# Feed-forward activation moved behind the next unit's probability copies, z transposed one step ahead, residual norms restaged, implied TensorE waits left out

## The chip, the cores and the metric

One core of a Trainium2 chip runs the whole program. The metric is the device time of one execution in microseconds (us); the time before is the median of three. Every engine (TensorE or PE, VectorE or DVE, ScalarE or ACT, GpSimd or POOL, and SyncE or SP, which issues the DMAs) works through its own instructions strictly in the order in which they are written, and the engines wait for each other through semaphores.

## The reference

Four blocks follow each other, each as `x = x + layernorm(block(layernorm(x)))`: a selective scan, local attention with a feed-forward part (two layers), a Mamba-2 block, and a mixture of experts. The change concerns the second block, the end of the first and the beginning of the third: the residual norms around the second.

```python
x = x + _layernorm(_L0_attn_ref(_layernorm(x), ...))     # the scan; its output is y below
x = x + _layernorm(_L0_ffn_ref(_layernorm(x), ...))      # the stage of the change
...
def _layer(x, wqkv, qs, ksc, wo, lg, lb, w1, b1, w2, b2):      # twice
    q, k, v = to_heads(split(shift_token(x) @ wqkv, 3))        # 8 heads of 64
    q = l2norm(q) * qs
    k = l2norm(k) * ksc
    q, k = rotary_xpos(q, k)
    o = local_attention(q, k, v)       # windows of 64, each sees itself and the one ahead of it
    x = x + o @ wo
    h = shift_token(x)
    h = (h - mean(h)) / sqrt(var(h) + 1e-05) * lg + lb
    a, g = split(h @ w1 + b1, 2)       # 341 columns each
    return x + (a * gelu(g)) @ w2 + b2
```

The tokens are 8 sequences of 512, each token a row of 128 numbers. `shift_token` takes the second half of a token's numbers from the token ahead of it.

## The kernel before

**Tiles and turns.** The stage is the function `stage1`. A unit is one tile of 128 tokens with all 8 heads, and four units are a sequence. One sequence in one layer is a turn: 16 turns (2 layers x 8 sequences) of 4 units, 64 units in all. All data stay in SBUF.

**Steps.** Each engine has a loop `for k in range(...)` over the same steps; `n, j = divmod(k, 4)` gives turn and step. In step k an engine does, in the order in which its loop is written, its part for units of different age: probabilities and outputs of unit k, the transposed output of unit k - 1, scores and softmax of unit k + 1, the normalised q and k of unit k + 2, and the projection of unit k + 3. "Step 0" to "step 3" below is the value of j. Feed-forward work of earlier turns and the residual norms stand in fixed places between them. Nothing but this order and the semaphores decides when something runs.

**One unit.** PE transposes z into `psF` (`transpose_z`, L732 to L741) once a turn, and ACT copies it in two halves to `hT`, the second one token further on, which is the token shift (`copy_z`, L955 and L957). PE projects (`project`, L742 to L755, three matmuls into `psA`). ACT squares q and k (L911), DVE rotates them (L1087 to L1089), copies v (L1106), sums the squares (L1095) and clips the sums (L1100). ACT makes the inverse norms in two small activations (`inverse_norms`, L916 and L918, into `rc`). POOL adds the halves of the rotation (L1022, L1025) and scales k by its inverse norm (`scale_k`, L1031, from `ck` and `rc` into `krn`). PE transposes q and k (`transpose_qk`, L795 to L808: q first, then k) and ACT copies them (L940, L942). PE lays down the mask by two matmuls and adds the scores (`scores`, L757 to L779, mask at L767). DVE takes the row maximum in two halves (`row_max`, L1112 and L1114), ACT the exponentials (L925, four for each half). PE transposes the probabilities (L792, two blocks of four), ACT copies them in two halves (L932), and PE makes the outputs (`outputs`, L810 to L822, in two blocks, one for each half). DVE divides by the softmax sum (L1122 and L1123), PE transposes that (`transpose_output`, L780 to L787), and ACT copies it (L949).

**Feed-forward part.** DVE's `norm` (L1144) and PE's `transpose_normed` come ahead of ACT's `scale_normed` (L964, in step 2), which scales into `fnT`. Three up chunks follow on PE (`up_chunk`, L842 to L853, in steps 3, 3 and 0), each taken from `psT` by DVE (value, L1154) and ACT (gate, L970). Then ACT does the Gelu of 1536 columns (`gelu`, L974), with a load of its table ahead of it and one of the table for exponential and logarithm behind it (L191). DVE multiplies value by Gelu (`apply_gates`, L1159, in step 1), and PE multiplies by w2 (`down`, L860 to L868, also in step 1). Turn 0 and turn 1 have no activation: the one that stands in turn n belongs to turn n - 2.

**Residual norms.** There are 16: eight on entry (of the scan's output y, with x added, then a second norm of that x, which gives z), eight on exit. Each has two parts, y and x. A part is DVE's statistics (L1165 to L1169; `add_residual` at L1179 adds the residual ahead of those of the x part), POOL's power and offset (`inverse_deviation`, L1048 and L1049) and ACT's scaling (`scale_rows`, L980, four activations, at the end of a step). Both parts share `nmean`, `nvar`, `nrstd` and `noff`. They are placed by these lines:

```python
NORMS, EARLY, LATE = 2 * BATCH, -2 * TILES, UNITS + 3 * TILES
at_step = lambda e, i: (TILES * (e - 2) if e < BATCH else TILES * (e + 3)) + i
```

So norm e has its y statistics at the end of step 0 of turn e - 2 on entry (e + 3 on exit), power and scaling of y in step 1, residual and x statistics in step 2, power and scaling of x in step 3.

**PE's waits.** `project` waits for up to seven semaphores, `outputs` for five, `scores` for two besides those for the buffers, one after the other; several are implied by others (the q copies, for instance, are ahead of the k copies on ACT).

## Time and profile before

| | |
|---|---|
| median of three executions | 1741.45 us (1739.39 to 1744.4) |
| the profiled execution, its own time | 1741.87 us |
| its span, first to last instruction | 1740.1 us |
| mean granted TensorE clock, share of full speed | 0.882 |
| busy shares | PE 76%, DVE 69%, ACT 57%, POOL 41% |
| the stage of the change, projections to last turn | 348 to 1190 us |

Busy shares are means over stages with different limits. The times of rows in the timeline are microseconds from the start of the span. The page of the profile has further parts: shares of 40 slices, DMA queues, the chain that ended last, the costliest groups and the DMA issues.

### The profile page before, as it was taken

To read this page: it belongs to the slowest core of one execution; us is meant where nothing else is said; L and a number is where in the kernel's file an instruction comes from. 1 tells how busy PE (TensorE), PEld (TensorE's weight loads), DVE (VectorE), ACT (ScalarE), POOL (GpSimd) and SP (SyncE) were. 2 spreads that over 40 slices of the span, in tenths; PEclk is the share of its full clock that TensorE was granted. 3 is DMA by queue.
4 is the path that set the end of the run, shared out by engine and by line. 5 is a ranking of instruction groups with operands and counts; after the bars stand their busy time and mean duration, and the time that the engine had idled before them with its cause. 6 is when DMAs were issued, how large, how long until landed. Compare 5 with 4: busy or idle time off the path is not lost. (4 is left out here: it accounts for less than half of the span.)

```text
span 1740.1 us, 31201 instructions
## 1 busy us (share of the span) xinstructions
PE 1325.4 (76%) x9851; PEld 891.3 (51%) x9851; DVE 1201.6 (69%) x3201; ACT 993.7 (57%) x2258; POOL 712.7 (41%) x782
## 2 busy tenths in 40 slices
PE   2378878577888888889999888885399999450984
PEld 1134444235565555566666556553256666340873
DVE  5788888457787778777767888774467878630673
ACT  4755555347677777676676777773334454540551
POOL 1367787533333333333323333331112223345465
PEclk9667676879999999999999999998679999855997
DMA  2000000200111101101110110110005010003210
GB/s 56 1 0 1 1 1 1 100 16 23 29 23 26 26 18 24 29 23 29 23 29 18 25 29 23 23 26 21 0 25 150 16 31 16 16 16 106 79 54 15
DMA packets 44498, 50.81 MB, mean 29 GB/s; under 512 B 21026, under 2 KB 32164, under 8 KB 44211
## 3 DMA queue, kind: packets, MB, share of 16 engines
q1 hardware_dynamic: 41554, 42.48, 9.5%
q0 software_dynamic: 2784, 6.35, 1.1%
q8 instruction: 83, 1.36, 0.3%
q14 instruction: 77, 0.62, 0.1%
HBM read 17.15 MB, written 11.97 MB: 17 GB/s over the span
## 5 line engine op out<-in xcount | busy, mean ns | idle before, releaser
L925 ACT ACTIVATE a_prob<-a_psS,a_nmax,a_rc 128x128 f32<-128x128 f32 x512 | 192.7, 457 | 137.5 <-DVE a_nmax L1114 135.6
L755 PE MATMUL a_psA<-s_wqkv,a_hT 128*128 128x512 f32 x384 | 188.0, 627 | 24.4 <-issue 23.0
L1022 POOL TENSOR_TENSOR a_qr<-a_cq,a_sq_rot 128x512 f32<-128x512 f32 x64 | 81.5, 1273 | 296.3 <-DVE a_sq_rot L1089 296.3
L1112 DVE TENSOR_REDUCE a_mraw<-a_psS 128x4 f32<-128x512 f32 x128 | 87.7, 685 | 77.7 <-PE a_psS L775 75.9
L820 PE MATMUL a_psA<-a_v_skew,a_probT 128*64 128x65 f32 x1024 | 86.5, 228 | 51.7 <-issue 49.7
L755 PEld LDWEIGHTS a_psA<-s_wqkv,a_hT 128*128 128x128 f32 x384 | 70.4, 196 | 102.5 <-issue 100.7
L399 POOL TENSOR_TENSOR s_root<-s_ss,con_sb 128x4 f32<-128x4 f32 x104 | 104.8, 1008 | 32.5 <-DVE s_ss L356 28.8
L1025 POOL TENSOR_TENSOR a_ck<-a_ck,a_sk_rot 128x512 f32<-128x512 f32 x64 | 81.7, 1277 | 75.3 <-DVE a_sk_rot L1089 75.3
L492 PE MATMUL s_psY<-s_hC,con_sb 128*128 128x320 f32 x208 | 110.7, 637 | 1.2 <-POOL s_hC L406 1.2
L1031 POOL TENSOR_TENSOR a_krn<-a_ck,a_rc 128x512 f32<-128x512 f32 x64 | 66.8, 1044 | 106.4 <-issue 93.0
L820 PEld LDWEIGHTS a_psA<-a_v_skew,a_probT 128*64 128x64 f32 x1024 | 70.4, 139 | 76.3 <-issue 76.3
L446 ACT COPY s_Cs<-s_psC 128x320 f32<-128x320 f32 x104 | 44.3, 426 | 107.8 <-POOL s_hC L406 92.1
L853 PE MATMUL a_psT<-a_fnT,s_up 128*128 128x512 f32 x192 | 96.1, 624 | 12.5 <-issue 8.5
L406 POOL TENSOR_TENSOR s_hC<-s_Cs,s_h 128x320 f32<-128x320 f32 x104 | 85.3, 823 | 32.7 <-DVE s_sq L351 31.7
L386 DVE TENSOR_TENSOR_SCAN s_h<-s_dA,s_dBx 128x352 f32<-128x352 f32 x104 | 93.3, 897 | 3.8 <-DVE s_dBx L381 0.2
L474 PE MATMUL s_psS<-s_sq,w_norm_ones 128*128 128x36 f32 x208 | 53.3, 348 | 52.6 <-DVE s_sq L351 52.2
L474 PEld LDWEIGHTS s_psS<-s_sq,w_norm_ones 128*128 128x128 f32 x208 | 43.7, 258 | 92.5 <-DVE s_sq L351 89.9
L820 PE MATMUL a_psA<-a_v,a_probT 128*64 128x65 f32 x1024 | 88.3, 230 | 0.0
L932 ACT COPY a_probT<-a_psS 128x512 f32<-128x512 f32 x128 | 69.5, 605 | 23.4 <-PE a_psS L792 23.2
L1154 DVE TENSOR_SCALAR a_hid<-a_psT,s_up 128x512 f32<-128x512 f32 x48 | 36.0, 750 | 66.2 <-PE a_psT L853 66.2
L1095 DVE TENSOR_REDUCE a_ss<-a_sq 128x8 f32<-128x512 f32 x128 | 81.2, 676 | 0.0
L1471 ACT ACTIVATE s_E<-s_psE 128x512 f32<-128x512 f32 x32 | 19.1, 597 | 104.2 <-PE s_psE L1389 104.1
(304 smaller groups left out, 3859.8 us busy)
## 6 DMA issues: line engine op xcount, KB each, us to landing
a_v_skew<-a_v SPq DMA_DIRECT2D x112, 130.0 KB, 2.3
by_expert<-s_pad SPq DMA_DIRECT2D x1, 5050.5 KB, 21.3
e_blk<-by_expert SPq DMA_DIRECT2D x39, 129.5 KB, 2.1
s_wts<-ew SPq DMA_DIRECT2D x8, 515.0 KB, 4.1
a_ft<-y_tok SPq DMA_DIRECT2D x16, 128.0 KB
a_ft<-y_tok SPq DMA_DIRECT2D x16, 127.0 KB
s_wqkv<-wqkv SPq DMA_DIRECT2D x1, 1536.0 KB, 9.5
s_Cs<-s_xc SPq DMA_DIRECT2D x8, 128.0 KB, 2.2
```

The lines of the kernel that those rows point to most:

```text
L386: step(dve, dve.tensor_tensor_scan(half(h[:, q, c, :], i), half(dA[:, c, :], i), half(dBx[:, q, c, :], i), 0.0, ALU.mult, ALU.add), S.h, m ...
L399: pool.tensor_tensor(root[:, i, :], ss[:, i, :], con["mhalf"][:, 0:HALF_B], ALU.pow).then_inc(S.root, 1)
L406: pool.tensor_tensor(by_chunk(hC[:, n, :]), by_chunk(Cs[:, n, :]), state_of(h[:, g % 2, :, :], n, 0), ALU.mult).then_inc(S.hC, 1)
L474: pe.matmul(psS[:, i, 0:(N + 1) * HALF_B], w["norm_ones"], flat(sq[:, i, :, :]), start=True, stop=True).then_inc(S.ones, 1)
L492: pe.matmul(psY[:, g % 2, 0:GW], con["ident"], hC[:, n, :], start=False, stop=n == N - 1).then_inc(S.Y, 1)
L755: pe.matmul(psA[:, i, :], h, w["wqkv"][:, layer(n), i, :], start=True, stop=True).then_inc(sem, 1)
L820: last = pe.matmul(psA[q:q + WINDOW, r, p * DV:(p + 1) * DV], probT[:, r, p, q:q + WINDOW], (v_skew, v)[half][:, j, 2 * p + r, :], start=T ...
L853: last = pe.matmul(psT[:, g, :], up_of(n)[:, first:first + P], fnT[:, :], start=True, stop=True)
L925: last = act.activation(prob[:, r, p, :], psS[:, r, p * P:(p + 1) * P], ACT.Exp, bias=nmax[:, r, p:p + 1], scale=rc[:, k % 4, h:h + 1])
L1022: pool.tensor_tensor(qr[:, :], cq[:, :], sq_rot[:, :], ALU.add).then_inc(S.qr, 1)
L1025: pool.tensor_tensor(ck[:, :], ck[:, :], sk_rot[:, :], ALU.add).then_inc(S.kr, 1)
L1112: step(dve, dve.tensor_reduce(mraw[:, r, :], psS[:, r, :].rearrange("p (h c) -> p h c", h=PAIRS), AX.X, ALU.max, negate=True), S.mraw, 2 * ...
```

## The change

Four edits, all in `stage1`:

1. **Activation.** `gelu` for turn n - 2 stood at the end of ACT's step 0, behind the squares. It now stands in step 1, behind both copies of the probabilities and ahead of the copy of the output.
2. **z transposed.** `transpose_z` (PE) and `copy_z` (ACT) of turn n + 1 stood in step 1 and now stand in step 0, on PE behind the third up chunk, on ACT behind the third gate copy. `hT` has two halves, used by turns in alternation.
3. **Norms.** The parts are placed one by one: y at steps 0, 2, 2 (DVE, POOL, ACT) of turn e - 3 on entry or e + 3 on exit, x at steps 3, 4, 5 from the same turn's start, which is its step 3 and steps 0 and 1 of the next. The first three have places of their own. The small buffers of the two parts are apart. In all there are as many norms and instructions as before; the x part's scaling reads x and writes z or xn as before.
4. **PE's waits.** Those that others imply are left out: `project` keeps four of seven at the most, `scores` one, for unit 0 alone, besides those for the buffers, `outputs` two of five; `transpose_qk`, `up_chunk`, `transpose_normed`, `down` and `transpose_output` lose one or two each. `project_out` has one more, for the copies of z of the turn after the next.

The diff, cut to its core:

```diff
-        hT = sb("hT", [P, SEQ + 1])
+        hT = sb("hT", [P, 2, SEQ + 1])
...
-        nmean, ndiff, nvar, nrstd, noff = (sb(n, [P, TILES]) for n in ("nmean", "ndiff", "nvar", "nrstd", "noff"))
+        nmean, ndiff, nvar, nrstd, noff = (sb(n, [P, 2, TILES]) for n in ("nmean", "ndiff", "nvar", "nrstd", "noff"))
...
-        NORMS, EARLY, LATE = 2 * BATCH, -2 * TILES, UNITS + 3 * TILES
-        at_step = lambda e, i: (TILES * (e - 2) if e < BATCH else TILES * (e + 3)) + i
+        NORMS, EARLY, LATE = 2 * BATCH, -3 * TILES, UNITS + 4 * TILES
+        first_steps = {0: (-12, -11, -11, -10, -9, -9), 1: (-8, -6, -6, -3, -2, -1), 2: (-2, -1, -1, 0, 1, 1)}
+        def norm_steps(e):
+            t = TILES * (e - 3) if e < BATCH else TILES * (e + 3)
+            return first_steps.get(e, tuple(t + d for d in (0, 2, 2, 3, 4, 5)))
...
             def project(k):
                 n, j = divmod(k, TILES)
-                pe.wait_ge(S.hT, n + 1)
+                if j == 0:
+                    pe.wait_ge(S.hT, n + 1)
...
                 at_least(pe, S.o, k - 2)
-                at_least(pe, S.rot_q, k)
+                at_least(pe, S.rot_k, k)
                 at_least(pe, S.sq_q, k)
-                at_least(pe, S.rot_k, k)
-                at_least(pe, S.sq_k, k)
-                at_least(pe, S.v, k)
-                h = hT[:, j * P:(j + 1) * P]
+                h = hT[:, n % 2, j * P:(j + 1) * P]
...
             def scores(k):
-                pe.wait_ge(S.qT, k + 1)
-                pe.wait_ge(S.kT, k + 1)
+                    pe.wait_ge(S.kT, 1)
...
             def outputs(k, r):
-                pe.wait_ge(S.v, k + 1)
-                pe.wait_ge(skew[j], (n + 1) * (32 if j else 16))
+                if r == 0:
+                    pe.wait_ge(skew[j], (n + 1) * (32 if j else 16))
+                else:
+                    pe.wait_ge(S.rot_k, min(k + 3, UNITS))
                 pe.wait_ge(PT[r], k + 1)
-                for sem in ((S.rot_q, S.sq_q), (S.rot_k, S.sq_k))[r]:
-                    pe.wait_ge(sem, min(k + 3, UNITS))
...
@@ PE's loop
-                if j == 1 and is_turn(n + 1):
+                if j == 0 and is_turn(n + 1):
                     transpose_z(n + 1)
@@ ACT's loop
                     copy_probabilities(k, 0)
                     copy_probabilities(k, 1)
+                if j == 1 and is_turn(n - 2):
+                    gelu(n - 2)
                 if is_unit(k - 1):
                     copy_output(k - 1)
                 if is_unit(k + 2):
                     inverse_norms(k + 2)
                 if j == 0 and is_turn(n - 2):
                     gate_chunk(n - 2, 2)
-                if j == 1 and is_turn(n + 1):
+                if j == 0 and is_turn(n + 1):
                     copy_z(n + 1)
...
                 if is_unit(k + 3):
                     squares(k + 3)
-                if j == 0 and is_turn(n - 2):
-                    gelu(n - 2)
...
-                for e in norms_at(k, 1):
-                    scale_rows(2 * e, rows(e), rows(e), S.ny)
-                for e in norms_at(k, 3):
-                    scale_rows(2 * e + 1, of_seq(z if e < BATCH else xn, e), of_seq(x, e), S.nx)
+                for f in norms_at(k, 2):
+                    scale_rows(f)
```

The order of instructions says more of edits 1 to 3 than these lines. First ACT, from the end of step 0 into step 1 of a turn without a norm, before and now (`a_sq` squares, `a_gl` gate and Gelu, `a_probT` transposed probabilities, `a_oT` transposed output, `a_rr` and `a_rc` inverse norms, `a_hT` transposed z, `a_prob` exponentials):

```order
L911 ACTIVATE a_sq<-a_psA 128x512 x2
L974 ACT_TABLE_LOAD
L974 ACTIVATE a_gl<-a_gl 128x1536
L191 ACT_TABLE_LOAD
L932 COPY a_probT<-a_psS 128x512 x2
L949 COPY a_oT<-a_psF 128x4x128
L916 ACTIVATE a_rr<-a_ss 128x16
L918 ACTIVATE a_rc<-a_rr 128x16
L955 COPY a_hT<-a_psF 64x512
L957 COPY a_hT<-a_psF 64x512
L925 ACTIVATE a_prob<-a_psS,a_nmax,a_rc 128x128 x8
```

```order
L912 ACTIVATE a_sq<-a_psA 128x512 x2
L933 COPY a_probT<-a_psS 128x512 x2
L975 ACT_TABLE_LOAD
L975 ACTIVATE a_gl<-a_gl 128x1536
L191 ACT_TABLE_LOAD
L950 COPY a_oT<-a_psF 128x4x128
L917 ACTIVATE a_rr<-a_ss 128x16
L919 ACTIVATE a_rc<-a_rr 128x16
L926 ACTIVATE a_prob<-a_psS,a_nmax,a_rc 128x128 x8
```

The Gelu with its two loads has changed places with the copies of the probabilities, and now stands ahead of the output's copy and the inverse norms; the two copies of z are gone from here.

Second, ACT at the end of step 2 and the start of step 3 in a turn with an entry norm, before and now (`a_kT` transposed k, `a_fnT` the feed-forward input, `y_tok` the scan's output):

```order
L942 COPY a_kT<-a_psT 128x4x128
L911 ACTIVATE a_sq<-a_psA 128x512 x2
L964 ACTIVATE a_fnT<-a_psT,s_up 128x512
L932 COPY a_probT<-a_psS 128x512 x2
L949 COPY a_oT<-a_psF 128x4x128
```

```order
L943 COPY a_kT<-a_psT 128x4x128
L912 ACTIVATE a_sq<-a_psA 128x512 x2
L965 ACTIVATE a_fnT<-a_psT,s_up 128x512
L984 ACTIVATE y_tok<-y_tok,a_noff,a_nrstd 128x128 x4
L933 COPY a_probT<-a_psS 128x512 x2
L950 COPY a_oT<-a_psF 128x4x128
```

The y part's scaling has come in ahead of the copies of the probabilities.

Third, DVE at the end of step 0 of turn 0, behind the clip of unit 3, before and now (`a_nstats`, `a_nmean`, `a_ndiff`, `a_nvar` statistics of a norm, `a_mraw` the row maximum):

```order
L1100 TENSOR_SCALAR a_ss<-a_ss 128x16
L1165 BN_STATS a_nstats<-y_tok 128x6 x4
L102 TENSOR_TENSOR a_nmean<-a_nstats 128x4
L104 TENSOR_TENSOR a_ndiff<-a_nstats 128x4
```

```order
L1101 TENSOR_SCALAR a_ss<-a_ss 128x16
L1180 TENSOR_TENSOR x_tok<-x_tok,y_tok 128x512
L1166 BN_STATS a_nstats<-x_tok 128x6 x4
L102 TENSOR_TENSOR a_nmean<-a_nstats 128x4
L104 TENSOR_TENSOR a_ndiff<-a_nstats 128x4
L106 TENSOR_TENSOR a_nvar<-a_nstats 128x4
L108 TENSOR_SCALAR a_nmean<-a_nmean 128x4
L110 SCALAR_TENSOR_TENSOR a_ndiff<-a_ndiff 128x4
L111 SCALAR_TENSOR_TENSOR a_nvar<-a_nvar,a_ndiff 128x4
L1170 TENSOR_SCALAR a_nvar<-a_nvar 128x4
L1166 BN_STATS a_nstats<-y_tok 128x6 x4
L102 TENSOR_TENSOR a_nmean<-a_nstats 128x4
```

The x part of norm 2 now stands there as well, ahead of a y part.

## Rows read from the trace of the kernel before

**Rows 1.** The page's part 1: busy us (share of the span) xinstructions of each engine.

```profile
PE 1325.4 (76%) x9851; PEld 891.3 (51%) x9851; DVE 1201.6 (69%) x3201; ACT 993.7 (57%) x2258; POOL 712.7 (41%) x782
```

**Rows 2.** Timeline of DVE, starts of turns 10, 11, 12: start us, duration us, what.

```profile
892.54 0.69 DVE L1123 TENSOR_TENSOR a_o<-a_psA,a_rinv 128x512 f32<-128x512 f32 x1
...
943.01 0.69 DVE L1123 TENSOR_TENSOR a_o<-a_psA,a_rinv 128x512 f32<-128x512 f32 x1
...
995.33 0.69 DVE L1123 TENSOR_TENSOR a_o<-a_psA,a_rinv 128x512 f32<-128x512 f32 x1
```

**Rows 3.** Waits of ACT, 340 to 1200 us: us, times, mean length of a wait.

```profile
ACT a_prob L925 <- DVE a_nmax L1114: 135.6, 113, 4.4
```

**Rows 4.** Timeline of ACT, turn 11; in brackets idle before and what ended it.

```profile
948.01 1.28 ACT L974 ACT_TABLE_LOAD   x1
949.30 1.49 ACT L974 ACTIVATE a_gl<-a_gl 128x1536 f32<-128x1536 f32 x1
...
952.10 1.07 ACT L932 COPY a_probT<-a_psS 128x512 f32<-128x512 f32 x2
...
953.81 0.22 ACT L918 ACTIVATE a_rc<-a_rr 128x16 f32<-128x16 f32 x1
...
956.88 1.51 ACT L925 ACTIVATE a_prob<-a_psS,a_nmax,a_rc 128x128 f32<-128x128 f32 x4 [1.21 <-DVE a_nmax L1114]
...
964.51 1.07 ACT L932 COPY a_probT<-a_psS 128x512 f32<-128x512 f32 x2 [0.84 <-PE a_psS L792]
...
973.98 0.83 ACT L964 ACTIVATE a_fnT<-a_psT,s_up 128x512 f32<-128x512 f32 x1
```

**Rows 5.** Timeline of PE, turn 11.

```profile
943.80 2.81 PE L755 MATMUL a_psA<-s_wqkv,a_hT 128*128 128x512 f32 x6 [0.28 <-issue]
...
950.02 1.04 PE L792 MATMUL a_psS<-con_sb,a_prob 128*128 128x128 f32 x8
951.18 0.63 PE L786 MATMUL a_psF<-con_sb,a_o 128*128 128x128 f32 x4
...
953.81 0.63 PE L739 MATMUL a_psF<-con_sb,y_tok 128*128 128x128 f32 x4 [0.23 <-ACT a_oT L949]
954.27 0.59 PE L767 MATMUL a_psS<-s_mask,s_ident 128*128 128x512 bf16 x2
...
961.12 2.92 PE L866 MATMUL a_psT<-s_w,a_hid 128*128 128x128 f32 x24 [0.48 <-issue]
963.87 1.04 PE L792 MATMUL a_psS<-con_sb,a_prob 128*128 128x128 f32 x8
...
965.30 0.25 PE L820 MATMUL a_psA<-a_v_skew,a_probT 128*64 128x65 f32 x1
```

**Rows 6.** Timeline of DVE, turn 11: row maxima of steps 0 and 1, product of value and Gelu.

```profile
955.95 0.69 DVE L1112 TENSOR_REDUCE a_mraw<-a_psS 128x4 f32<-128x512 f32 x1 [2.84 <-PE a_psS L775]
...
958.43 1.76 DVE L1159 TENSOR_TENSOR a_hid<-a_hid,a_gl 128x1536 f32<-128x1536 f32 x1
...
967.61 0.69 DVE L1112 TENSOR_REDUCE a_mraw<-a_psS 128x4 f32<-128x512 f32 x1
```

**Rows 7.** POOL's power of the norms, 340 to 1260 us (min/median/max ns), and timeline, stage's end.

```profile
L1048 POOL TENSOR_TENSOR a_nrstd<-a_nvar,con_sb x31: 1007/1019/2456, 344.6 to 1246.5; 128x4 f32<-128x4 f32 x31
```

```profile
1197.00 1.76 DVE L1159 TENSOR_TENSOR a_hid<-a_hid,a_gl 128x1536 f32<-128x1536 f32 x1
1197.17 2.46 POOL L1048 TENSOR_TENSOR a_nrstd<-a_nvar,con_sb 128x4 f32<-128x4 f32 x1 [13.12 <-DVE a_nvar L1169]
```

**Rows 8.** Timeline, entry of the stage: first hT copy, last scaling ahead of the probability copies, row maximum.

```profile
348.85 0.58 ACT L955 COPY a_hT<-a_psF 64x512 f32<-64x512 f32 x1 [1.26 <-PE a_psF L739]
...
378.21 1.71 ACT L980 ACTIVATE y_tok<-x_tok,a_noff,a_nrstd 128x128 f32<-128x128 f32 x4
...
396.21 0.69 DVE L1112 TENSOR_REDUCE a_mraw<-a_psS 128x4 f32<-128x512 f32 x1
```

**Rows 9.** PE's projection line in the whole trace: count, min/median/max ns.

```profile
L755 PE MATMUL a_psA<-s_wqkv,a_hT x384: 592/592/1222, 350.1 to 1155.3; 128*128 128x512 f32 x192
```

More of the change, by code:

```diff
@@ L782, in transpose_output @@
                 at_least(pe, S.oT, k)
[L783 to L784 removed]
+                if k % TILES == 0:
+                    at_least(pe, S.z_att, k // TILES)
+                if k == 0:
+                    pe.wait_ge(S.hT, 2)
                 for p in range(PAIRS):
@@ L802, in transpose_qk @@
                     chunk_taken(n - 1, 0)
-                for bank, src, made, taken, sem in ((0, qr, S.qr, S.qT, S.qt), (1, krn, S.krn, S.kT, S.kt)):
+                for bank, src, made, sem in ((0, qr, S.qr, S.qt), (1, krn, S.krn, S.kt)):
                     pe.wait_ge(made, k + 1)
-                    at_least(pe, taken, k)
                     for p in range(PAIRS):
@@ L836, in transpose_normed @@
                 pe.wait_ge(S.qT, min((n + 1) * TILES + 5, UNITS))
-                at_least(pe, S.value, n * KH)
                 for j in range(TILES):
@@ L842, in up_chunk @@
             def up_chunk(n, c):
-                pe.wait_ge(S.fnT, n + 1)
-                ahead = min((n + 1) * TILES + (5, 6, 6)[c], UNITS)
-                pe.wait_ge(S.qT, ahead)
-                pe.wait_ge(S.kT, ahead)
+                pe.wait_ge(S.kT, min((n + 1) * TILES + (5, 6, 6)[c], UNITS))
                 if c:
@@ L849, in up_chunk @@
                 else:
+                    pe.wait_ge(S.fnT, n + 1)
                     at_least(pe, S.z_ffn, n)
@@ L862, in down @@
                 pe.wait_ge(S.kT, min((n + 2) * TILES + 4, UNITS))
-                pe.wait_ge(S.gate, (n + 1) * KH)
                 for j in range(TILES):
@@ L870, in _ @@
             pe.wait_ge(S.edges, 5)
-            for k in range(-AHEAD, UNITS + 2 * TILES):
+            for k in range(-AHEAD - 1, UNITS + 2 * TILES):
                 n, j = divmod(k, TILES)
@@ L975, in gelu, with scale_rows @@
                 load_ln_exp(nc, act)
-            def scale_rows(f, dst, src, sem):
+            def scale_rows(f):
+                e, second = divmod(f, 2)
+                src = of_seq(x, e) if second else rows(e)
+                dst = of_seq(xn, e) if second and e >= BATCH else rows(e)
                 act.wait_ge(S.noff, f + 1)
                 for j in range(TILES):
-                    last = act.activation(dst[:, j, :], src[:, j, :], ACT.Identity, bias=noff[:, j:j + 1], scale=nrstd[:, j:j + 1])
-                last.then_inc(sem, 1)
+                    last = act.activation(dst[:, j, :], src[:, j, :], ACT.Identity, bias=noff[:, second, j:j + 1], scale=nrstd[:, second, j:j + 1])
+                last.then_inc((S.ny, S.nx)[second], 1)
             load_ln_exp(nc, act)
@@ L1046, in inverse_deviation @@
                 pool.wait_ge(S.nveps, f + 1)
-                at_least(pool, (S.nx, S.ny)[second], e + second)
-                step(pool, pool.tensor_tensor(nrstd[:, :], nvar[:, :], con["mhalf"][:, 0:TILES], ALU.pow), S.nrs, f + 1)
-                pool.tensor_tensor(noff[:, :], nmean[:, :], nrstd[:, :], ALU.mult).then_inc(S.noff, 1)
+                at_least(pool, (S.ny, S.nx)[second], e)
+                i = second
+                step(pool, pool.tensor_tensor(nrstd[:, i, :], nvar[:, i, :], con["mhalf"][:, 0:TILES], ALU.pow), S.nrs, f + 1)
+                pool.tensor_tensor(noff[:, i, :], nmean[:, i, :], nrstd[:, i, :], ALU.mult).then_inc(S.noff, 1)
             for k in range(EARLY, LATE):
@@ L1054, in _ @@
                     scale_k(k + 2)
-                for e in norms_at(k, 1):
-                    inverse_deviation(2 * e)
-                for e in norms_at(k, 3):
-                    inverse_deviation(2 * e + 1)
+                for f in norms_at(k, 1):
+                    inverse_deviation(f)
                 if k == EARLY + 1:
@@ L1220, in _ @@
                     value_chunk(n - 1, 1)
-                for e in norms_at(k, 0):
-                    output_statistics(e)
+                for f in norms_at(k, 0):
+                    (output_statistics, add_residual)[f % 2](f // 2)
                 if k == EARLY:
                     edges()
-                for e in norms_at(k, 2):
-                    add_residual(e)
 def layout1(a, np):
```

21 lines of the change are left out of this document (10 added, 11 removed).

## The prediction

> **What bounds the kernel now.** First the page's shares [rows 1]: no engine is full, and nearly half of the span, 348 to 1190 us, is the stage that the diff touches. Its waits come next [rows 3]: over it ACT waits 135.6 us for the row maxima, 113 times. So the stage is a ring, not a full engine: row maximum (DVE), exponentials (ACT), transposes of the probabilities (PE), their copies (ACT), first outputs and next scores (PE), next row maximum. A delay anywhere on the ring is paid whole.
>
> The length of a turn (four units, steps 0 to 3) is read from one DVE line of the timeline, the division by the softmax sum, which runs once a unit. From 892.54 to 943.01 a turn without residual norms takes 50.47 us, from 943.01 to 995.33 one with a norm 52.32 [rows 2]. The difference, 1.85 us, I split into some 1.5 of ACT's scaling of the x part in step 3 (four such activations take about 1.7 [rows 8]) and some 0.35 of DVE's statistics in step 2. Ten turns (1 to 5 and 11 to 15) have a norm.
>
> In the interval from step 0 to step 1 ACT is the bound: behind the squares stand table load, Gelu, table load (948.01 to 952.10), though the transposes of the probabilities had begun at 950.02. One step later, where nothing is in the way, the copies follow such a start by 964.51 - 963.87 = 0.64 us. The copies then wait until 952.10, PE's z transposes until 953.81, and the next row maximum comes at 955.95 [rows 4 to 6].
>
> For the entry of the stage three rows are enough: what stands ahead of the first hT copy, of the first probability copies, and of the row maximum of unit 2 [rows 8].
>
> **The change, part by part, for turn 11.**
>
> *Activation moved.* The first copy can start at 950.02 + 0.64 = 950.66, 1.44 earlier. PE's outputs can follow at about 951.65 (the o transposes at 951.18 wait for z and take 0.46, as the z ones at 953.81 do), and from first output to row maximum are 965.30 to 967.61 = 2.31 us: 953.96, 2.0 earlier than 955.95 [rows 5, 6]. But the Gelu with its two loads, 952.10 - 948.01 = 4.09 us, now stands behind the copies: 950.66 + 1.07 + 4.09 = 955.8. The o copy and the two small inverse-norm steps (in the present order they start with the copies' end and end at 953.81 + 0.22, 0.86 later) bring that to about 956.8. The exponentials cannot start before, and they start at 956.88 now [rows 4]. The 2.0 us are lost again: term 0.
>
> *What is queued behind.* The inverse norms now come out at 956.8 instead of 954.0. POOL's scaling of k waits for them, PE's second half of the q/k transposes for that, and the projection is queued behind on PE. Undisturbed it would be free: k scaled by 957.9, transposes 0.46, projection at 958.4 and over by 961.2, when the down projection starts anyway (961.12) [rows 5]. But DVE's product of value and Gelu keeps its distance to the row maximum, 958.43 - 955.95 = 2.48, so it runs from 956.44 to 958.2 [rows 6], across POOL's start at 956.9. In the present order POOL has nothing for it there. What happens when it has is shown at the stage's end: a POOL power of 4 columns, 1.02 us at the median of 31, starts 0.17 us behind such a product and takes 2.46, ending 0.87 behind the product's end [rows 7]. So k is scaled at 958.2 + 1.0 = 959.2, the projection starts at 959.65, is over at 962.4, and the down projection, the next transposes and row maximum come 1.3 us late. Bounds for this kernel's POOL operation, which the trace never shows there: 0 (POOL comes first, or is not held) and the whole product, 1.76. I take 1.3, from the 0.87 behind the product plus the start-up. Fourteen activations lie in the ring: 14 x 1.3 = **+18.2**.
>
> The Trainium skill's page GPSIMD Engine Reference (summary table) says that GpSimd shares its SBUF interfaces with VectorE and contends with VectorE instructions that have two SBUF inputs. By that rule the product, with two SBUF inputs, is of the kind that blocks, and its new neighbour pays; the trace agrees in the 2.46 us. Without such a rule the two would run side by side and the sum would be 18.2 lower.
>
> *z transposed in step 0.* Taking it out of the interval 0 to 1 gives nothing, since ACT bounds it. Behind the last up chunk, in a PE block that leads straight to the scores, it costs 953.81 to 954.27 = 0.46 [rows 5]: 14 x 0.46 = 6.4, less 0.8 in turn 1, where no activation stands in the interval 0 to 1 and taking the transposes out does pay: **+5.6**. ACT's two hT copies (about 0.6 us each [rows 8]) cost nothing: they stand where ACT waits for the row maximum, behind the last gate copy. If that cover were gone they would cost up to 1.2 a turn.
>
> *Norms.* The x part's scaling leaves step 3 for step 1, under the down projection, and its statistics leave step 2: -1.85 x 10. The y part's scaling leaves step 1, where it was hidden so, for step 2, behind the fnT activation and ahead of the copies. At 973.98 that activation ends at 974.81 with the transposes long begun, so ACT bounds there: +1.5 in nine turns. The last turn gains 1 less, being followed by no further unit. -18.5 + 13.5 + 1 = **-4.0**. The doubled buffers only cut waits.
>
> *PE waits left out.* The first output starts at 965.30, the first of the two copies (together 964.51 to 965.58, so about 0.6 each) ends near 965.1: 0.2 us [rows 4, 5]. The projection starts 0.1 us behind the division (943.01 + 0.69 = 943.70, PE at 943.80) [rows 2, 5]. Where PE has work in hand the waits cost nothing: the mask matmuls follow the four z transposes after 0.46 us, 0.11 each as inside a block, with three waits between [rows 5]. Worth between 0 and those latencies whole; I take 0.06 at three outputs and 0.05 once, 0.25 a turn: **-3.7**.
>
> *Entry.* One scaling more stands ahead of the first hT copy, which had 1.26 idle; between 0.4 and 1.7, taken 1.1. Ahead of the first probability copies are two scalings instead of one, the present one with the squares before it and the copies behind it at once: +1.6 [rows 8]. z of turn 1 in the step before: +0.8. DVE does x statistics of norm 2 and y statistics of norm 3 in one step, and the row maximum at 396.21 starts already as statistics end, without idle [rows 8]: +2.8 (3.1 us of work, 0.3 covered). Later steps give back 0.9. **+5.4**. The drain at the end: -0.3 (one buffer wait of POOL less, one DVE step more).
>
> **Sum:** 0 + 18.2 + 5.6 - 4.0 - 3.7 + 5.4 - 0.3 = +21.2. The sum is made against the profiled execution, 1741.87 us (span 1740.1), which is 0.4 above the median of 1741.45: 1763.
>
> **Rivals.**
>
> *No collision.* If POOL comes first, by 0.4 us or more either way of my two start times, the product is held 1 us instead, and its successor on DVE has that long: the 18.2 go. +3.0, 1745. For it: the margin is only 0.4. Against: all terms of both start times come from regular rows. It decides where the k scaling starts relative to the product.
>
> *Faster.* As the last, and the PE waits are worth the whole start latency. Each unit then saves 0.15 at the output and 0.05 at the projection, 64 x 0.2 = 12.8 instead of 3.7: 1741.9 + 3.0 - 9.1 = 1736, or below where norms fit better. It decides from a gap under 0.1 us between first copy and first output. For it: the gaps are there in every step, three of five waits go. Against: the packed blocks.
>
> *A drain at each table load.* Now the Gelu starts 949.30 - 948.01 = 1.29 us behind the start of its load, which is the load's own 1.28 [rows 4], and no drain shows. With 1.38 more at each load in the new place, 28 loads in the ring, +38.6: 1802. The Trainium skill's page ScalarE: Activation LUTs (What ACT_TABLE_LOAD costs) has a switch at about 1283 ns plus about 1380 ns of drain; the trace agrees with the first number alone.
>
> *A colder entry.* The longer stalls of the entry could leave PE at its slow pace for some steps more; a projection matmul takes 0.59 us at the median and up to 1.22 [rows 9]. Three steps with a whole projection at that pace, 6 x 0.45 us more each (2.8 us becomes 5.5 at most), are +8: 1771. Against: the first steps run so now already.
>
> **Chances.** Forecast 0.55, with a range of its own from 1755 to 1770; no collision 0.20; faster 0.15; drain 0.03; colder entry 0.07. About 0.3% (5 us) is what a measurement of this kernel can tell from no change. Faster 0.15; same 0.15 (most of "no collision"); slower 0.70. The range of 1738 to 1770 leaves out most of "faster", the drain and half of the colder entry. The bounds of the collision, 0 and 24.6, and of the waits lie in it.
>
> **What the profile would show.** Right: the k scaling of step 1 above 2 us on POOL while DVE's product runs; the down projection about 1.3 us later behind its step's exponentials; the exponentials of steps 0 and 1 as far apart as now; ACT's y scaling ahead of the step 2 copies with PE idle 2 us before the outputs; step 3 about 1.0 shorter. Turns: about 53.5 with a norm (52.32 + 1.3 + 0.46 - 0.35 - 0.25), 52.0 without. Wrong: a k scaling of 1.04 us there, or turns under 50.5; then the collision or the wait term failed. The entry is wrong if the row maximum now at 396.21 comes less than 4 us later.

## The result: slower by 76.7 us, three and a half times what was forecast

The changed kernel takes 1818.36 us at the median (1816.51 to 1819.84) where the kernel before takes 1741.69 in the same session: ratio 1.0415, 95% interval 1.0376 to 1.0453. The forecast was 1763 with a range of 1738 to 1770. The sign was right, the size was not, and no rival named it.

The page's part 1 of the changed kernel, and the line of the projection in its part 5, now and in the kernel before (busy us, mean ns; then idle time before, and what ended it):

```profile
PE 1378.7 (76%) x9787; PEld 926.7 (51%) x9851; DVE 1211.1 (67%) x3201; ACT 989.8 (54%) x2258; POOL 726.2 (40%) x782
L759 PE MATMUL a_psA<-s_wqkv,a_hT 128*128 128x512 f32 x384 | 218.5, 714 | 18.4 <-DVE a_o L1124 11.5
L755 PE MATMUL a_psA<-s_wqkv,a_hT 128*128 128x512 f32 x384 | 188.0, 627 | 24.4 <-issue 23.0
```

The same work keeps PE busy for 53 us more than in [rows 1]. Nothing was added to PE, so it worked more slowly: a projection matmul takes 714 ns in the mean instead of 627. This is the first thing that the page says, and it is no wait.

Next, the division by the softmax sum, as in [rows 2], from the start of turn 10 to that of turn 11 (timeline of DVE):

```profile
934.64 0.69 DVE L1124 TENSOR_TENSOR a_o<-a_psA,a_rinv 128x512 f32<-128x512 f32 x1
946.64 0.69 DVE L1124 TENSOR_TENSOR a_o<-a_psA,a_rinv 128x512 f32<-128x512 f32 x1
964.73 0.69 DVE L1124 TENSOR_TENSOR a_o<-a_psA,a_rinv 128x512 f32<-128x512 f32 x1
976.18 0.69 DVE L1124 TENSOR_TENSOR a_o<-a_psA,a_rinv 128x512 f32<-128x512 f32 x1
989.24 0.69 DVE L1124 TENSOR_TENSOR a_o<-a_psA,a_rinv 128x512 f32<-128x512 f32 x1
```

The turn takes 54.6 us instead of 50.5. The first interval is 12.0 us where it was 14.0, the second 18.1 where it was 12.1. So the change did win what it was made of, and lost three times as much one step later. The table below has the four intervals of turn 10 (no norm) and turn 12 (with a norm) for every kernel of this study; each number is the difference of two such starts.

```
kernel                        turn 10                  turn 12
before                    14.0 12.1 11.5 12.8      14.0 12.1 11.9 14.3
after                     12.0 18.1 11.4 13.1      12.0 17.8 15.4 13.1
e1_activation_back        13.2 12.1 11.5 13.1      13.2 12.1 15.5 13.1
e2_activation_alone       18.2 12.1 11.5 12.8      18.8 12.1 11.9 14.3
e3_activation_behind_norms 12.0 15.3 11.5 13.1     12.0 15.0 14.6 13.1
e4_pe_filled              12.0 15.2 11.5 13.1      12.0 15.2 13.8 13.1
e5_norms_alone            14.0 12.1 11.5 12.8      14.0 12.1 15.5 12.9
e6_waits_alone            14.0 12.1 11.5 12.6      14.0 12.1 11.9 14.2
e7_z_alone                13.3 12.1 11.5 13.2      13.3 12.1 11.9 14.7
e8_one_input              12.0 14.4 11.5 13.0      12.0 14.4 13.8 13.1
e9_z_and_waits            13.2 12.2 11.4 13.1      13.2 12.1 11.9 14.5
e10_new_order             12.0 13.6 12.3 13.1      12.0 13.5 11.9 14.5
e11_norms_filled          14.0 12.1 11.5 12.8      14.0 12.1 13.9 12.8
e12_statistics_inside     12.0 13.4 11.8 13.1      12.0 13.3 11.9 14.5
```

Summed over all intervals of the stage, the changed kernel's trace is 71.3 us longer: -27.5 in step 0, +78.3 in step 1, +24.9 in step 2 and -9.0 in step 3 of turns 2 to 15, and +4.7 in turns 0 and 1. The first division comes 2.0 later. The rest of the program differs by up to 15 us from one profiled execution to another, whatever the kernel, so intervals of the stage are compared here and whole times only by their ratios.

**Step 1 of turn 10 in the changed kernel.** Timeline of ACT, DVE and POOL, then of PE, from the transposes of the probabilities (PE, 941.63) on:

```profile
942.27 1.07 ACT L933 COPY a_probT<-a_psS 128x512 f32<-128x512 f32 x2 [2.66 <-PE a_psS L797]
943.36 1.28 ACT L975 ACT_TABLE_LOAD   x1
944.66 1.48 ACT L975 ACTIVATE a_gl<-a_gl 128x1536 f32<-128x1536 f32 x1
...
948.19 0.22 ACT L919 ACTIVATE a_rc<-a_rr 128x16 f32<-128x16 f32 x1
948.31 2.88 ACT L926 ACTIVATE a_prob<-a_psS,a_nmax,a_rc 128x128 f32<-128x128 f32 x8
...
945.56 0.69 DVE L1113 TENSOR_REDUCE a_mraw<-a_psS 128x4 f32<-128x512 f32 x1 [3.01 <-PE a_psS L778]
948.04 1.76 DVE L1160 TENSOR_TENSOR a_hid<-a_hid,a_gl 128x1536 f32<-128x1536 f32 x1
948.53 2.17 POOL L1033 TENSOR_TENSOR a_krn<-a_ck,a_rc 128x512 f32<-128x512 f32 x1 [6.62 <-issue]
```

```profile
941.63 1.04 PE L797 MATMUL a_psS<-con_sb,a_prob 128*128 128x128 f32 x8
...
946.06 0.66 PE L811 MATMUL a_psT<-con_sb,a_qr 128*128 128x128 f32 x4
950.76 1.11 PE L811 MATMUL a_psT<-con_sb,a_krn 128*128 128x128 f32 x4 [4.04 <-POOL a_krn L1033]
951.66 5.23 PE L759 MATMUL a_psA<-s_wqkv,a_hT 128*128 128x512 f32 x6
956.73 2.84 PE L867 MATMUL a_psT<-s_w,a_hid 128*128 128x128 f32 x24
```

Measured from the transposes, the row maximum comes 3.9 us behind, the product 6.4, POOL's scaling of k 6.9, and it ends 9.1 behind, all as worked out. Then read the bracket: PE was idle for 4.04 us between its q and its k transposes. The k transposes take 1.11 us instead of the q ones' 0.66, and the projection 5.23 instead of 2.81 [rows 5]; in the other turns from 2 to 14 it takes 4.77 to 5.23, behind the same gap. The busy times by stretch of the same core have the cause in their column PEclk (the granted clock):

```profile
core 0: us, PE busy (x) PEld busy (x) DVE busy (x) ACT busy (x) POOL busy (x), PEclk, DMA share, GB/s
942.70:946.70 4.00, 3.84 (x73) 2.88 (x74) 1.07 (x4) 3.95 (x5) 0.00 (x0) 1.00 0.21 45
946.70:950.80 4.10, 0.06 (x2) 0.05 (x1) 3.06 (x4) 4.06 (x12) 2.17 (x1) 0.88 0.08 18
950.80:951.70 0.90, 0.90 (x5) 0.90 (x6) 0.00 (x0) 0.86 (x3) 0.00 (x0) 0.50 0.08 18
951.70:957.00 5.30, 5.30 (x10) 2.26 (x10) 1.42 (x4) 1.67 (x3) 1.27 (x1) 0.53 0.23 52
957.00:959.60 2.60, 2.60 (x25) 2.60 (x25) 2.60 (x6) 0.00 (x0) 0.64 (x1) 1.00 0.22 51
```

In the idle stretch the clock falls from 1.00 to 0.50 (2.4 to 1.2 GHz): the 0.88 is its mean there. It comes back with the projection almost over. All of turns 2 to 14 have a step 1 of 17.6 us or more. The Trainium skill's page TensorE: Matmul & The Clock Gate (section HAM oscillation) describes such a loop: a wait in each round brings the clock down, so that each round begins at the lower one. By that rule the gap is paid twice, once as idle time and once in the work behind it; the trace agrees, 13 rounds of 13. The gap follows from the prediction's own terms, which do not ask what it does to PE.

**Step 2 of turn 12.** PE's first output and the first up chunk behind it, with ACT's scaling of the y part ahead (timelines):

```profile
1083.95 1.68 ACT L984 ACTIVATE y_tok<-y_tok,a_noff,a_nrstd 128x128 f32<-128x128 f32 x4
1085.49 1.10 ACT L933 COPY a_probT<-a_psS 128x512 f32<-128x512 f32 x2
...
1086.25 0.24 PE L824 MATMUL a_psA<-a_v_skew,a_probT 128*64 128x65 f32 x1 [2.19 <-ACT a_probT L933]
...
1087.25 3.23 PE L855 MATMUL a_psT<-a_fnT,s_up 128*128 128x512 f32 x4
```

Busy times by stretch, columns as above:

```profile
1084.00:1086.20 2.20, 0.06 (x1) 0.00 (x0) 1.76 (x5) 2.20 (x7) 1.27 (x1) 1.00 0.52 118
1086.50:1089.00 2.50, 2.50 (x17) 1.47 (x15) 0.00 (x0) 0.91 (x4) 1.04 (x1) 0.50 0.02 7
```

The scaling costs its 1.5 us as forecast. The up chunk takes 3.23 us where it takes 1.98 at the full clock (see e11): the same thing again, behind a gap of only 2.19 us. Here the clock is still at 1.00 in the gap and at 0.50 in the work right behind it.

### The profile page after: what moved, and what is told of

Its sections match the earlier page's. It is cut to its first block and busy times, and to the rows that moved or that the text cites. A ratio compares the mean times of both kernels' runs of the same rounds, so it can differ in the third digit from the quotient of the medians.

```text
span 1818.0 us, 30626 instructions
## 1 busy us (share of the span) xinstructions
PE 1378.7 (76%) x9787; PEld 926.7 (51%) x9851; DVE 1211.1 (67%) x3201; ACT 989.8 (54%) x2258; POOL 726.2 (40%) x782
## 5 line engine op out<-in xcount | busy, mean ns | idle before, releaser
L759 PE MATMUL a_psA<-s_wqkv,a_hT 128*128 128x512 f32 x384 | 218.5, 714 | 18.4 <-DVE a_o L1124 11.5
L1033 POOL TENSOR_TENSOR a_krn<-a_ck,a_rc 128x512 f32<-128x512 f32 x64 | 82.4, 1287 | 140.2 <-issue 132.8
L759 PEld LDWEIGHTS a_psA<-s_wqkv,a_hT 128*128 128x128 f32 x384 | 81.6, 227 | 110.0 <-issue 85.0
L855 PE MATMUL a_psT<-a_fnT,s_up 128*128 128x512 f32 x192 | 106.6, 682 | 10.1 <-ACT a_kT L943 6.3
L811 PE MATMUL a_psT<-con_sb,a_krn 128*128 128x128 f32 x256 | 47.0, 314 | 68.8 <-POOL a_krn L1033 68.8
L912 ACT ACTIVATE a_sq<-a_psA 128x512 f32<-128x512 f32 x128 | 71.4, 628 | 44.1 <-PE a_psA L759 44.1
L1088 DVE TENSOR_TENSOR a_cq<-a_psA,s_rot_tab 128x512 f32<-128x512 f32 x64 | 44.1, 689 | 73.0 <-PE a_psA L759 73.0
```

Source lines behind the costliest of these rows:

```text
L759: pe.matmul(psA[:, i, :], h, w["wqkv"][:, layer(n), i, :], start=True, stop=True).then_inc(sem, 1)
L855: last = pe.matmul(psT[:, g, :], up_of(n)[:, first:first + P], fnT[:, :], start=True, stop=True)
L1033: pool.tensor_tensor(heads(krn[:, :]), heads(ck[:, :]), spread(rc[:, k % 4, HEADS:2 * HEADS], 2, DH), ALU.mult).then_inc(S.krn, 1)
```

## The experiments

Theory A, formed on these rows: both losses are PE's clock, which falls in a gap that the new order opens; the rest is the collision on POOL at the size forecast. Theory B: the loss lies elsewhere in the change. Shares below are ratios to the kernel before, with 95% intervals, and intervals are those of the table.

**e1, the activation put back.**

```diff
@@ ACT's loop of the changed kernel
-                if j == 1 and is_turn(n - 2):
-                    gelu(n - 2)
...
                     squares(k + 3)
+                if j == 0 and is_turn(n - 2):
+                    gelu(n - 2)
```

> The changed kernel with the activation (and its two table loads) put back to the end of ACT's step 0; all else of the change stays. Theory A (the activation ahead of the inverse norms holds POOL's scaling of k, PE is idle some 4 us between the q and the k transposes of step 1, and the projection behind the gap then runs at the lower clock, 5.2 us instead of 2.8): intervals of the division by the softmax sum back to 14.0 and 12.1 in steps 0 and 1, 14 times 4.0 less, so about 1762. Theory B (the loss comes from PE's missing waits, from z in step 0 or from the norms): little moves, above 1795.

Measured 1753.38, ratio 1.0024 [1.0004, 1.0045]. The step 1 interval is 12.1 in every turn with a projection. Step 0 is 13.2 and not 14.0, which no term had: see e7. Put against the change's 1.0415, the place of the activation costs 3.9%, 68 us of 76.7. Theory B falls for these 68.

**e2, the activation alone.** The same two hunks the other way round, in the kernel before.

> The kernel before with the activation alone moved behind the copies of the probabilities of step 1; z transposes, norms and waits as before. Theory A: PE is idle between q and k transposes here too, though the z transposes stand in that gap and cut it in two. If the clock falls all the same, 14 times 4.0 more, about 1797; if the cut is enough to keep it, only the collision's 1.3 is left, about 1760. Theory B: within 10 us of 1741.

Measured 1804.03, ratio 1.0319 [1.0280, 1.0358]: near the higher figure of 1797, but by another path. The intervals lengthen in step 0, not in step 1. Timeline of PE and ACT:

```profile
937.66 0.63 PE L786 MATMUL a_psF<-con_sb,a_o 128*128 128x128 f32 x4
943.04 0.63 PE L739 MATMUL a_psF<-con_sb,y_tok 128*128 128x128 f32 x4 [4.14 <-ACT a_oT L949]
944.40 1.99 PE L775 MATMUL a_psS<-a_kT,a_qT 64*64 64x128 f32 x32
...
939.52 1.48 ACT L974 ACTIVATE a_gl<-a_gl 128x1536 f32<-128x1536 f32 x1
942.31 0.59 ACT L949 COPY a_oT<-a_psF 128x512 f32<-128x512 f32 x1
```

The z transposes need the bank that the output's copy empties, and that copy now stands behind the Gelu. So PE is idle 4.14 us in front of the z transposes, and the scores behind them take 1.99 us instead of 1.10, at a granted clock of 0.50. The changed kernel, with z in step 0, has no such gap there; the two edits belong together. The expectation that z would cut the gap in two was wrong: z is itself what waits.

**e3, the activation behind the inverse norms.**

```diff
@@ ACT's loop of the changed kernel
-                if j == 1 and is_turn(n - 2):
-                    gelu(n - 2)
                 if is_unit(k - 1):
                     copy_output(k - 1)
                 if is_unit(k + 2):
                     inverse_norms(k + 2)
+                if j == 1 and is_turn(n - 2):
+                    gelu(n - 2)
```

> The changed kernel with the activation still in step 1 but behind the output's copy and the inverse norms, ahead of the exponentials. Theory A: POOL scales k from about 3.3 us behind the transposes of the probabilities instead of 6.9, beside no product, PE's gap closes, projection 2.8 us; the product of value and Gelu still starts 6.4 behind, so the down projection can start about 8.4 behind instead of 15.3, and the step 1 interval falls under 12.1: between 1725 and 1745. Theory B: above 1795.

Measured 1775.26, ratio 1.0149 [1.0108, 1.0191]. The first gap closes as expected: POOL scales k in 1.04 us, the projection takes 2.81. But a new one opens, and the forecast of 1725 to 1745 failed on it. Timeline of PE:

```profile
920.95 2.81 PE L759 MATMUL a_psA<-s_wqkv,a_hT 128*128 128x512 f32 x6 [0.28 <-issue]
925.95 4.54 PE L867 MATMUL a_psT<-s_w,a_hid 128*128 128x128 f32 x24 [2.19 <-ACT a_kT L943]
```

The down projection writes the bank from which ACT copies k, and that copy stands behind eight exponentials. After 2.19 us idle it takes 4.54 us instead of 2.92 [rows 5], with the clock at 0.50. Not every time: in two of the turns from 2 to 14 the same gap is followed by 2.92 us. There step 1 takes 13.6 us instead of 15.0 to 15.3, still more than the 12.1 of the kernel before, so the gap costs by itself too.

**e4, PE kept at work in the gap.**

```diff
@@ transpose_qk of the changed kernel
                 for bank, src, made, sem in ((0, qr, S.qr, S.qt), (1, krn, S.krn, S.kt)):
+                    if bank == 1 and j == 1 and is_turn(n - 2):
+                        for i in range(FILL):     # 30
+                            pe.transpose(psT[:, 1, 0:P], con["ident"], con["ident"])
                     pe.wait_ge(made, k + 1)
```

> The changed kernel with 30 transposes of the identity put between the q and the k transposes of step 1 in the 14 turns with an activation; their result is overwritten by the k transposes at once. They take about 3.5 of the 4.1 us in which PE is idle. Theory A: the granted clock stays at 1.0 and the projection takes 2.8 us, so 14 times 2.4 less, about 1784. Rival C (the projection is slow for another reason than the clock, or PE's added work costs as much as it saves): 1815 or more.

Measured 1771.43, ratio 1.0136 [1.0098, 1.0174]. Work that nobody uses makes the kernel 2.8% faster than the change without it, 49 us by the ratios (39 to 58 with their intervals). Timeline of PE, POOL and DVE, and the stretch from the k transposes to the projection's end (columns as above):

```profile
921.28 3.44 PE L812 MATMUL a_psT<-con_sb 128*128 128x128 f32 x30
925.48 0.66 PE L815 MATMUL a_psT<-con_sb,a_krn 128*128 128x128 f32 x4 [0.76 <-POOL a_krn L1037]
925.98 2.74 PE L760 MATMUL a_psA<-s_wqkv,a_hT 128*128 128x512 f32 x6
...
923.25 2.18 POOL L1037 TENSOR_TENSOR a_krn<-a_ck,a_rc 128x512 f32<-128x512 f32 x1 [6.61 <-issue]
...
922.77 1.76 DVE L1164 TENSOR_TENSOR a_hid<-a_hid,a_gl 128x1536 f32<-128x1536 f32 x1
...
925.48:928.70 3.22, 3.22 (x12) 1.78 (x13) 1.35 (x3) 2.20 (x6) 0.23 (x1) 1.00 0.40 91
```

Nothing that waits has changed: POOL's scaling still takes 2.18 us. The k transposes take 0.66 instead of 1.11 and the projection 2.74 instead of 5.23, together 2.9, and step 1 is 15.2 instead of 18.1, 2.9 again. The clock is now at 1.00. This is the experiment that shows the clock to be the cause. By the intervals of all turns its part is smaller than by the ratios: the stage is 39 us shorter than in the changed kernel, 35.4 of them in steps 0 and 1. With it out of the way, steps 0 and 1 together take 27.2 where the kernel before takes 26.1, and e1, with the activation in its old place and z in its new one, 25.3.

**e8, the product with one SBUF input**, on top of e4. The value factor of the feed-forward part is left out, the DVE instruction stays in its place:

```diff
-                dve.tensor_tensor(hid[:, :, :], hid[:, :, :], gl[:, :, :], ALU.mult).then_inc(S.hid, 1)
+                dve.tensor_scalar(hid[:, :, :], gl[:, :, :], 1.0, None, ALU.mult).then_inc(S.hid, 1)
```

> The changed kernel with the 30 filling transposes, and with the product of value and Gelu replaced by a tensor_scalar that reads the Gelu alone: the value factor of the feed-forward part is left out. If DVE's two SBUF inputs are what holds POOL, the k scaling of step 1 takes 1.04 us instead of 2.17 and a turn is 1.2 shorter, 16 us less than with the product. If any DVE instruction on 1536 columns holds it, it still ends behind DVE's.

Measured 1760.89, ratio 1.0112 [1.0097, 1.0126]. Timelines of POOL and DVE:

```profile
919.74 1.37 POOL L1037 TENSOR_TENSOR a_krn<-a_ck,a_rc 128x512 f32<-128x512 f32 x1 [6.62 <-issue]
...
919.25 0.96 DVE L1164 TENSOR_SCALAR a_hid<-a_gl 128x1536 f32<-128x1536 f32 x1
```

The instruction with one input takes 0.96 us instead of 1.76, and POOL still ends 0.90 behind its end, as it does behind the product (925.43 - 924.53 = 0.90). So one input holds POOL as well; what shrinks is the length of the hold, by 0.8, and step 1 with it, from 15.2 to 14.4. The whole times do not separate the two (1.0136 and 1.0112, with intervals that overlap); the intervals of step 1 do, in all 13 turns. The answer to the question asked is the second one. The Trainium skill's page SBUF — State Buffer (section Who interferes with whom) says that GpSimd can be locked out both by VectorE instructions with two SBUF inputs and by `tensor_scalar` and copies in a mode that uses the shared ports; both runs agree with it. The reading in the prediction, that two inputs are what matters, was too narrow.

**e5, the norms alone**: the new table of places, the parts' buffers apart, all else as before.

> The kernel before with the new places of the norms' parts and the buffers of the two parts apart, nothing else of the change. Theory A: the y scaling ahead of the probability copies of step 2 lets PE idle some 2 us, the outputs and the first up chunk behind it run at the lower clock (up chunk 3.3 us instead of 2.0), so step 2 of a turn with a norm takes about 15.4 instead of 11.9 and step 3 about 13.0 instead of 14.3: 9 times 2.2 and some 4 at the entry, 1746 plus 24 = 1770. As predicted before (each scaling at its own 1.5 only): within 5 us of the kernel before.

Measured 1756.12, ratio 1.0102 [1.0081, 1.0122], 18 us; the prediction's own terms for norms and entry, -4.0 and +5.4, would have given 1.4, and theory A's 24 were too many. The intervals of step 2 sum to 25.1 us more and those of step 3 to 11.9 less in turns 2 to 15. Theory A had nine times 3.5 more in step 2. The trace has that in six turns; in turn 11 the up chunk came at the full clock and the step is only 2.0 longer, and so is that of turn 15.

**e11, the norms alone, PE kept at work.**

```diff
@@ PE's loop, ahead of the first outputs
+                if j == 3 and is_turn(n - 1) and norms_at(k - 1, 2):
+                    pe.wait_ge(S.kT, min(n * TILES + 5, UNITS))
+                    at_least(pe, S.z_ffn, n - 1)
+                    for i in range(18):
+                        pe.transpose(psT[:, 1, 0:P], con["ident"], con["ident"])
```

> The kernel with the norms' new places alone, and 18 transposes of the identity on PE ahead of the outputs of step 3 where ACT scales a y part; the up chunk overwrites them. Theory A: PE keeps its clock, the up chunk behind takes 2.0 instead of 3.3 us, the interval is 13.9 instead of 15.5, some 8 times 1.6 less than the 1756 of the norms alone: about 1743. Rival: the loss is ACT's place in the order alone and it stays at 1756 or grows.

Measured 1750.16, ratio 1.0016 [0.9996, 1.0036], 0.9% or 15 us less than e5 (10 to 20 with the intervals; 11 by the stage's intervals in the traces). The interval goes from 15.5 to 13.9. The up chunk ahead and after (timelines of PE, e5 and e11):

```profile
1093.58 3.22 PE L859 MATMUL a_psT<-a_fnT,s_up 128*128 128x512 f32 x4
```

```profile
1032.91 1.98 PE L859 MATMUL a_psT<-a_fnT,s_up 128*128 128x512 f32 x4
```

What is left is 13.9 against the 11.5 of a turn without a norm, 2.4 us. The scaling is 1.5 of them, 0.8 a hold of DVE by POOL (timeline of DVE):

```profile
1024.94 0.99 DVE L1125 TENSOR_TENSOR a_nmax<-a_mraw,a_rc 128x4 f32<-128x4 f32 x1
```

This step takes 0.16 us in the kernel before (1022.80, the same place). Here POOL, with the y part's power and offset ahead of it, adds to `y_tok` from 1024.64 to 1025.91. All that follows comes 0.8 later, the transposes ahead of `scale_normed` too. No term of the prediction has this.

**e6, the waits alone; e7, z alone.** e6 is the change's list of dropped waits on the kernel before, e7 the doubled `hT` with `transpose_z` and `copy_z` in step 0.

> The kernel before without the implied PE waits, all else as before. Predicted 3.7 us faster; a rival has 10 to 13 us faster (every output block and every projection earlier by a start latency). A steps table tells: a step without feed-forward work shorter by 0.06 or by 0.2.

> The kernel before with z transposed and copied in step 0 instead of step 1, with two halves of hT, all else as before. Predicted 5.6 slower. What the first runs suggest instead: with the activation back in its old place the interval from step 0 to step 1 is 13.2 instead of 14.0 and step 3 13.1 instead of 12.8, so 5 to 8 us faster.

e6: 1738.13, ratio 0.9975 [0.9967, 0.9984], 4.4 us faster, forecast 3.7. Its intervals in turns 2 to 14 are 2.6 us shorter in all, 2.1 of them in step 3, where the forecast had 0.25 spread over the steps of each turn. Its last turn is 4.1 us longer. Down projections of the last turn, in the kernel before and in e6 (timelines of PE):

```profile
1169.67 2.92 PE L866 MATMUL a_psT<-s_w,a_hid 128*128 128x128 f32 x24 [3.58 <-DVE a_hid L1159]
```

```profile
1166.18 5.46 PE L859 MATMUL a_psT<-s_w,a_hid 128*128 128x128 f32 x24 [3.62 <-ACT a_kT L935]
```

PE stood still as long in both, and only in e6 did the clock fall, to 0.50. e7 and e9 show the 5.46 too. Why the kernel before was spared in its profiled execution is open. It means that a difference of some 4 us in a stage's sum may be this one place.

e7: 1740.72, ratio 0.9999 [0.9977, 1.0020]. Step 3 is 0.4 us longer, as the prediction had it (0.46). But step 0 is 0.7 shorter, where it had nothing. Turns 2 to 14 are 5.2 us shorter together; the last turn, 3.8 longer, and the first two, 0.7 longer, cancel that. In [rows 4] and [rows 5] the z transposes wait for the output's copy, which stands behind the copies of the probabilities; ACT bounds the interval up to 952.10 and z the next 0.7. The estimate of 5 to 8 us faster made from e1 fits turns 2 to 14 and fails on the whole time.

**e9, z and waits; e10, the activation in a better place; e12, and DVE's statistics moved.** e9 is the changed kernel with activation and norms as before. e10 is e9 with the activation behind the inverse norms, and:

```diff
@@ ACT's loop
+                early = j == 1 and is_turn(n - 2)
+                if is_unit(k + 2) and early:
+                    copy_qk(k + 2)
                 if is_unit(k + 1):
                     exponentials(k + 1, 0)
                     exponentials(k + 1, 1)
-                if is_unit(k + 2):
+                if is_unit(k + 2) and not early:
                     copy_qk(k + 2)
```

> The changed kernel with the activation in its old place and the norms in their old places: what stays is z in step 0 and PE's waits left out. From the waits alone (0.25% faster) and z alone (step 1 begins 0.7 earlier, step 0 0.4 later, turn 0 1.2 longer): 3 to 8 us faster than the kernel before, steps 13.3, 12.1, 11.5, 13.0 in a turn without a norm.

> As e9, with the activation in step 1 behind the inverse norms, and in that step ACT's copies of q and k ahead of the exponentials. The run with the activation behind the norms showed PE idle 2.2 us ahead of the down projection, which waited for the k copy behind the exponentials, and then at the lower clock (4.5 us instead of 2.9). Theory A: with the copies ahead both go, the step 1 interval is 11.5 to 12 and the step 0 interval 12.0, so 14 times 1.5 to 2 less than e9: about 1712. A rival: the down projection then waits for the product, or the copies hold up the exponentials by as much, and it is no faster than e9.

e9: 1735.37, ratio 0.9941 [0.9924, 0.9958], 10 us faster where 3 to 8 were forecast. e10: 1736.23, ratio 0.9953 [0.9930, 0.9975], no faster than e9, and its forecast of 1712 failed. Step 1 fell from e3's 15.3 only to 13.5, where e9 has 12.1. By its timeline the chain has gone to DVE (PE's scores first):

```profile
908.08 1.10 PE L772 MATMUL a_psS<-a_kT,a_qT 64*64 64x128 f32 x32
...
908.40 0.86 DVE L1132 BATCH_NORM_STATS2 a_fstats<-a_ft 128x6 f32<-128x128 f32 x4
910.58 0.68 DVE L1126 TENSOR_TENSOR y_tok<-y_tok,a_psT 128x512 f32<-128x512 f32 x1
911.18 0.68 DVE L1110 TENSOR_REDUCE a_mraw<-a_psS 128x4 f32<-128x512 f32 x1
911.90 0.91 DVE L1112 TENSOR_TENSOR a_nmax<-a_mraw,a_rc 128x4 f32<-128x4 f32 x1
```

The scores are there at 909.18, but the row maximum has statistics and the residual of the down projection ahead of it and starts at 911.18. PE is idle 1.51 us for that residual, then 0.86 for POOL, and the projection behind runs at a clock of 0.50 in this turn (913.70, 4.53 us): hence the 12.3 of step 2 in the table. Two more turns from 2 to 14 show that. e12 puts the statistics between DVE's copy of v and its rotation of k, in turns with an activation.

> As e10, with DVE's feed-forward statistics of step 1 (2.2 us) between the copy of v and the rotation of k, where DVE waits 1.4 us for the squares, instead of at the step's end, where the next row maximum stands behind them (scores ready 2 us before it starts). If DVE's order is what keeps e10 from gaining, the interval of step 1 goes from 13.5 to about 12.1, 13 times 1.4 less: 1718. If it is something else (projection and squares late as well), within 5 us of e10's 1736.

Measured 1731.97, ratio 0.9919 [0.9892, 0.9946]: step 1 went from 13.5 to 13.3, not to 12.1. The timeline of DVE says why:

```profile
908.64 0.87 DVE L1132 BATCH_NORM_STATS2 a_fstats<-a_ft 128x6 f32<-128x128 f32 x4 [1.24 <-DMA a_ft<-y_tok]
```

In the new place the statistics wait 1.24 us for the token-shifting DMA, so the idle time meant for them is spent waiting, and the scores are again ready 2.0 us before the row maximum starts. That DVE's order is what holds step 1 up is thus read from the timelines, and no run here shows it. e12 has the lowest time of the study, but its interval overlaps e9's, and the two were timed in different sessions; that it beats e9 is not shown.

## Why the prediction was wrong, step by step

- **Activation moved, term 0, and what is queued behind it, +18.2.** Place and order were right. From the transposes, forecast and measured: row maximum 3.9 and 3.9, product 6.4 and 6.4, POOL's start 6.9 and 6.9, POOL's end 9.2 and 9.1. The collision is there in all 14 turns. **The failed step** is the sentence that the projection "is over at 962.4": it took its 2.8 us from [rows 5], where PE comes to it at the full clock, though by the same sum PE had stood still for 4 us. Measured are 2.0 to 2.4 us more for the projection and 0.45 for the k transposes, in 13 turns. Steps 0 and 1 of turns 2 to 15 are 50.8 us longer than before; with PE filled (e4) they are 15.4 longer, not far from the forecast's 18.2, and the other 35.4 are the clock. The ratios have more for it, 49, with 39 to 58 allowed.
- **z in step 0, +5.6.** Wrong by a gain left out: e7 measures no change. The cost of 0.46 is there, but taking the transposes out of step 0's interval did pay, 0.7 a turn, and not only in turn 1.
- **Norms, -4.0, and entry, +5.4.** Together 18 us in e5 instead of 1.4. The +1.5 for the scaling was right, the clock behind it was missing, of which e11 gets 15 us back by the ratios, and so was DVE held by POOL, 0.8 a turn with a norm. The entry itself came out near the forecast: +2.0 at the first division and +4.7 in turns 0 and 1.
- **PE waits, -3.7.** Measured 4.4, the interval of 1.6 to 3.3 thousandths being 3 to 6 us. The sum is right, the places are not: 0.06 at three outputs and 0.05 once were taken, and the trace has some 0.15 in step 3 and next to nothing elsewhere. That the total fits is partly luck.
- **Rivals.** No collision: refuted, 2.17 us on POOL. Faster: its premise, a whole start latency per wait, is refuted by e6. The drain at table loads: none, the Gelu follows its load after 1.30 us. The colder entry had the right quantity, a projection at 1.22 us a matmul [rows 9], and looked for it in the one place where PE is slow anyway. The miss is 55 us. The two effects of the clock are worth 49 and 15 us by the ratios and 39 and 11 by the intervals of the stage, which makes them most of it; whether they are all of it is not shown.
- **What was said to show it wrong.** None of the signs listed as wrong would have; a projection longer than 2.81 us in step 1 should have stood among them. Of those listed as right two failed: turns of 53.5 and 52.0 us are 58.3 and 54.6, and the down projection of step 1 starts 4.2 us later behind the exponentials, not 1.3 (948.31 to 956.73, against 956.88 to 961.12 before).

## What to carry to other kernels

When an estimate says that PE will stand idle longer than it does now, the matmuls behind the gap cannot be priced from rows that follow no gap: give them the price at half clock as a bound, and say at which gap it applies. It is a bound and not a price: here 2.19 us were enough in 11 of 13 turns of e3, and 3.58 were not in the last turn of the kernel before. And a place in a hand-ordered engine is judged by what stands behind the moved instruction there (inverse norms, k copies, output copy): in the change, e2, e3 and e10 the same activation opened its gap on PE at another instruction each time, the k transposes, the z transposes, the down projection and the q transposes.

## What the runs showed of the hardware that was not expected

The clock fell in the gap of 4.04 us between matmuls, and right behind those of 2.19 and 4.14, where the idle stretch itself still shows 1.00. It then stayed at half for up to the next 6 us of dense work. It does not fall each time: behind 2.19 us (e3) in 11 turns of 13, behind some 3.6 us in the last turn of e6, e7 and e9 and not of the kernel before. Filling transposes of 0.11 us each kept it up, with 0.76 us left idle.

POOL and DVE hold each other in both directions. A POOL scaling of 1.04 us takes 2.17 beside a DVE product of 1.76; and in e10 above DVE's `a_nmax` step of 4 columns, 0.16 us in most places, takes 0.91 while POOL scales k from 911.74 to 912.78. This short DVE step behind the row maximum is thus exposed to POOL's place as well.
